# A Mamba, MoE and low-rank FFN layer: low-rank pairs multiplied out, one projection for B, C and dt

## The diff under test

U1 and V1 are multiplied into one 128 x 512 matrix once, in iteration 0, by TensorE; U2 and V2 into one 512 x 128 matrix. For this U1 and U2 are transposed on TensorE and ScalarE copies the results into SBUF. Stage F then has four products of 512 columns (up) and 16 products of 128 columns (down), and the bias b2, split into three bfloat16 terms, is added by a product with ones. In stage A one product pair gives 128 rows: three copies of B, one of C, and dt; C is no longer carried in three copies. The dt product reads its rows from there. Units of many steps differ.

```diff
-    "F_T": 0, "F_P": 1, "F_H0": 2, "C_out": 5, "F_H1": 3, "F_H2": 4, "F_H3": 6, "C_T": 7, "C_router": 8, "C_rank": 10, "F_Q": 12, "A_T": 13, "A_xi0": 15, "A_xi1": 17, "A_z0": 18, "A_z1": 20, "F_out": 19, "A_dt": 21, "A_BC": 22, "A_dd0": 23, "A_dd1": 25,
+    "F_T": 0, "F_H0": 2, "F_H1": 3, "F_H2": 5, "C_out": 4, "F_H3": 6, "C_T": 7, "C_router": 8, "C_rank": 10, "F_out": 13, "A_T": 11, "A_xi0": 16, "A_xi1": 18, "A_z0": 20, "A_z1": 21, "A_BC": 23, "A_dd0": 24, "A_dd1": 25,
...
-    "C_last": 0, "C_gate": 2, "B_init": 3, "C_squares": 5, "C_norm": 8, "C_route": 10, "C_choose": 11, "C_expo": 17, "C_slots": 12, "C_weigh": 21, "C_scatter": 13, "E_gather": 21, "E_stats": 29, "F_act": 8, "F_norm": 28, "A_load": 7, "A_squares": 9, "A_norm": 9, "A_silu": 22, "A_one": 22, "A_gate": 22, "A_split": 24, "A_soft": 27, "A_delta": 29, "A_dx": 29, "C_store": 28, "C_rows": 29,
+    "C_last": 0, "C_gate": 2, "B_init": 3, "C_squares": 5, "C_norm": 5, "C_route": 10, "C_choose": 11, "C_expo": 13, "C_slots": 12, "C_weigh": 24, "C_scatter": 12, "E_gather": 21, "E_stats": 29, "F_act": 8, "F_norm": 21, "A_load": 10, "A_squares": 9, "A_norm": 9, "A_silu": 21, "A_one": 22, "A_gate": 22, "A_split": 24, "A_soft": 27, "A_delta": 29, "A_dx": 29, "C_store": 28, "C_rows": 29,
...
-        w_bc = sb("w_bc", [P, NH, 3, 2 * NS])
-        w_dt = sb("w_dt", [R, DI])
+        w_proj = sb("w_proj", [P, NH, 4 * NS + R])
+        w_dt = sb("w_dt", [P, DI])
...
+        w_ffn1 = sb("w_ffn1", [P, FFN])
+        w_ffn2 = sb("w_ffn2", [P, NQ, D])
+        b2_rest = sb("b2_rest", [3, D])
+        b2_terms = sb("b2_terms", [3, D], BF16)
+        b2_ones = sb("b2_ones", [3, P], BF16)
...
-                if k == TAKE["F_P"]:
-                    take("F_P", s, p_ffn[:, :], misc[0:RANK, :])
...
-                if k == TAKE["F_Q"]:
-                    take("F_Q", s, q_ffn[0:RANK, :], misc[0:RANK, :])
...
-                if k == TAKE["A_dt"]:
-                    take("A_dt", s, dt_in[:, :], misc[0:R, :])
...
-                    take("A_BC", s, bc_full, misc[0:3 * 2 * NS, :])
+                    take("A_BC", s, projected, misc[:, :])
                     act.wait_ge(misc_taken, s.misc("A_BC") + 1)
 
                     wait(act, b_filled, s.count("A", NS, -NS))
-                    act.activation(bc[q][:, :], bc_full, ACT.Copy).then_inc(bc_ready, 1)
+                    act.activation(bc[q][:, :], projected[0:3 * NS, :], ACT.Copy).then_inc(bc_ready, 1)
...
+                    if s.i0 == 0 and k == 15:
+                        act.wait_ge(u_turned, 1)
+                        act.activation(u1T[:, :], up_bank[0:RANK, 0:P], ACT.Copy).then_inc(u_kept, 1)
+                        act.activation(u2T[:, :, :].rearrange("p q n -> p (q n)"), g_bank[0:RANK, :], ACT.Copy).then_inc(u_kept, 1)
+                    if s.i0 == 0 and k == 17:
+                        act.wait_ge(folded, 1)
+                        act.activation(w_ffn1[:, :], up_bank[:, :], ACT.Copy).then_inc(w_ffn_ready, 1)
+                        act.activation(w_ffn2[:, :, :].rearrange("p q n -> p (q n)"), g_bank[:, :], ACT.Copy).then_inc(w_ffn_ready, 1)
...
+            def turn_low_rank():
+
+                pe.wait_ge(ffn_weights, 16 * N_FFN)
+                pe.transpose(up_bank[0:RANK, 0:P], w_u1[:, :], ident[:, :])
+                for f in range(NQ):
+                    last = pe.transpose(g_bank[0:RANK, f * P:(f + 1) * P], w_u2[:, f, :], ident[:, :])
+                last.then_inc(u_turned, 1)
+
+            def fold_low_rank():
+
+                pe.wait_ge(u_kept, 2)
+                pe.matmul(up_bank[:, :], u1T[:, :], w_v1[:, :], start=True, stop=True)
+                for f in range(NQ):
+                    last = pe.matmul(g_bank[:, f * P:(f + 1) * P], u2T[:, f, :], w_v2[:, :], start=True, stop=True)
+                last.then_inc(folded, 1)
+
+            def down_ffn(part):
+
+                for j in (2 * part, 2 * part + 1):
+                    for f in range(NQ):
+                        last = pe.matmul(misc_tok[:, j, :], h_ffn[:, f, j * P:(j + 1) * P], w_ffn2[:, f, :],
+                                         start=False, stop=(j == NJ - 1 and f == NQ - 1))
+                return last
...
+                    if s.i0 == 0 and k == 14:
+                        turn_low_rank()
+                    if s.i0 == 0 and k == 16:
+                        fold_low_rank()
...
-                        if k == MISC["F_P"]:
-                            bank_free("F_P", s)
-                            pe.matmul(misc[0:RANK, :], w_u1[:, :], x1T, start=True, stop=True).then_inc(misc_filled, 1)
                         for f in range(NQ):
                             if k == MISC[f"F_H{f}"]:
                                 bank_free(f"F_H{f}", s)
-                                pe.matmul(misc[:, :], w_v1[:, f * P:(f + 1) * P], p_ffn[:, :], start=True,
+                                pe.matmul(misc[:, :], w_ffn1[:, f * P:(f + 1) * P], x1T, start=True,
                                           stop=True).then_inc(misc_filled, 1)
-                        if k == MISC["F_Q"] - 1:
-                            bank_free("F_Q", s)
+                        if k == MISC["F_out"] - 1:
+                            bank_free("F_out", s)
+                            pe.matmul(misc_tok, b2_ones[:, :], b2_terms[:, :].unsqueeze(1).to_broadcast([3, NJ, D]),
+                                      start=True, stop=False)
                             pe.wait_ge(h_act, s.count("F", 1, 1))
-                            for f in range(2):
-                                pe.matmul(misc[0:RANK, :], w_u2[:, f, :], h_ffn[:, f, :], start=(f == 0), stop=False)
-                        if k == MISC["F_Q"]:
-                            for f in range(2, NQ):
-                                last = pe.matmul(misc[0:RANK, :], w_u2[:, f, :], h_ffn[:, f, :], start=False,
-                                                 stop=(f == NQ - 1))
-                            last.then_inc(misc_filled, 1)
-                    if s.has("F") and k == MISC["F_out"]:
-                        bank_free("F_out", s)
-                        for j in range(NJ):
-                            last = pe.matmul(misc_tok[:, j, :], q_ffn[:, j * P:(j + 1) * P], w_v2[:, :],
-                                             start=True, stop=True)
-                        last.then_inc(misc_filled, 1)
+                            down_ffn(0)
+                        if k == MISC["F_out"]:
+                            down_ffn(1).then_inc(misc_filled, 1)
...
-                        if k == MISC["A_dt"]:
-                            bank_free("A_dt", s)
+                        if k == MISC["A_BC"]:
+                            bank_free("A_BC", s)
                             pe.wait_ge(act_x_ready, s.count("A", NH, NH))
                             for half in range(NH):
-                                last = pe.matmul(misc[0:R, :], w_x[:, half, 0:R], act_x[:, half, :],
-                                                 start=(half == 0), stop=(half == NH - 1))
-                            last.then_inc(misc_filled, 1)
-                        if k == MISC["A_BC"]:
-                            bank_free("A_BC", s)
-                            for half in range(NH):
-                                last = pe.matmul(misc[0:3 * 2 * NS, :], w_bc[:, half, :, :], act_x[:, half, :],
+                                last = pe.matmul(misc[:, :], w_proj[:, half, :], act_x[:, half, :],
                                                  start=(half == 0), stop=(half == NH - 1))
                             last.then_inc(misc_filled, 1)
                         for half in range(NH):
                             if k == MISC[f"A_dd{half}"]:
                                 bank_free(f"A_dd{half}", s)
-                                pe.matmul(misc[:, :], w_dt[:, half * P:(half + 1) * P], dt_in[:, :], start=True,
+                                pe.matmul(misc[:, :], w_dt[P - R:P, half * P:(half + 1) * P], projected[P - R:P, :], start=True,
...
+            def split_b2():
+
+                dve.wait_ge(b2_loaded, 16)
+                dve.tensor_copy(b2_terms[:, :], b2_rest[:, :]).then_inc(b2_step, 1)
+                dve.wait_ge(b2_step, 1)
+                dve.tensor_tensor(out=b2_rest[:, :], in0=b2_rest[:, :], in1=b2_terms[:, :], op=ALU.subtract).then_inc(b2_step, 1)
+                dve.wait_ge(b2_step, 2)
+                dve.tensor_copy(b2_terms[0:2, :], b2_rest[0:2, :]).then_inc(b2_step, 1)
+                dve.wait_ge(b2_step, 3)
+                dve.tensor_tensor(out=b2_rest[0:1, :], in0=b2_rest[0:1, :], in1=b2_terms[0:1, :],
+                                  op=ALU.subtract).then_inc(b2_step, 1)
+                dve.wait_ge(b2_step, 4)
+                dve.tensor_copy(b2_terms[0:1, :], b2_rest[0:1, :]).then_inc(b2_step, 1)
...
-                    dve.tensor_tensor(out=bc_rest, in0=bc_full, in1=bc[q][:, :], op=ALU.subtract).then_inc(rest_ready, 1)
```

(53 more changed lines are left out.)

## The computation

```python
# in the Mamba block
dbc = xi @ x_proj_w                      # xi: 256 wide
delta = softplus(dbc[..., :64] @ dt_proj_w + dt_proj_b)
Bm = dbc[..., 64:80]
Cm = dbc[..., 80:]
# per state n of 16: h = exp(d_t * A) * h + (d_t * x_t) * B_t ; y = sum_n h * C_t
...
# the network
P = x @ U1                               # 128 -> 32
H = gelu(P @ V1 + b1)                    # 32 -> 512
Q = H @ U2                               # 512 -> 32
ffn = Q @ V2 + b2                        # 32 -> 128
```

## The kernel as it stood

| | before |
|---|---|
| median of 3 runs | 1144.79 us (1143.98 to 1148.12) |
| profiled execution, its own time | 1150.26 us |
| span of the profiled execution | 1148.5 us |
| PE (TensorE) busy | 930.6 us, 81% |
| DVE (VectorE) busy | 825.6 us, 72% |
| POOL (GpSimd) busy | 597.4 us, 52% |
| ACT (ScalarE) busy | 526.5 us, 46% |

### Profiler output for the unedited kernel

The page is one execution under the profiler, slowest core; times in us unless marked ns, Lnnn a source line. Parts: engine busy times, 40 slices in busy tenths (PEclk is TensorE's granted clock), DMA queues, the critical chain, the costliest instruction groups (busy, mean ns, idle before and its releaser), DMA issues. The chain is left out here.

```text
span 1148.5 us, 14852 instructions
## 1 busy us (share of the span) xinstructions
PE 930.6 (81%) x4488; PEld 579.8 (50%) x4488; DVE 825.6 (72%) x1257; ACT 526.5 (46%) x1159; POOL 597.4 (52%) x593
## 2 busy tenths in 40 slices
PE   2458677988989999899989998998899778778714
PEld 1123233566555656565556556654656456666601
DVE  2198987988898888878997889788879872432210
ACT  1534633645464646564556456554555324223301
POOL 1164757545666477646864776476655651240051
PEclk9779879989999999999999989999999999878956
DMA  4111113546454554554554446445544554464300
GB/s 122 38 46 56 56 46 103 184 159 207 170 185 143 168 180 138 171 175 163 169 179 148 142 159 204 127 150 174 190 160 145 209 151 132 142 208 142 120 27 10
DMA packets 81537, 160.73 MB, mean 140 GB/s; under 512 B 12337, under 2 KB 55442, under 8 KB 81458
## 3 DMA queue, kind: packets, MB, share of 16 engines
q1 hardware_dynamic: 77362, 151.38, 39.8%
q0 software_dynamic: 4096, 8.40, 2.5%
HBM read 143.35 MB, written 16.38 MB: 139 GB/s over the span
## 5 line engine op out<-in xcount | busy, mean ns | idle before, releaser
L557 POOL TENSOR_TENSOR hc<-h,c_rows 128x512 f32<-128x512 f32 x256 | 324.3, 1282 | 232.9 <-DVE h L1016 167.1
L1016 DVE TENSOR_TENSOR_SCAN h<-decay,carry,bank 128x512 f32<-128x512 f32 x256 | 327.7, 1280 | 25.3 <-ACT decay L587 0.5
L836 PE MATMUL bank<-hc,ident 128*128 128x512 f32 x512 | 268.8, 626 | 7.5 <-POOL hc L557 7.5
L1008 DVE TENSOR_TENSOR bank<-dx,bank 128x512 f32<-128x512 f32 x256 | 177.1, 692 | 14.8 <-PE bank L773 6.2
L587 ACT ACTIVATE decay<-delta,a_neg 128x512 f32<-128x512 f32 x256 | 169.3, 711 | 3.7 <-DVE delta L1198 3.5
L792 PEld LDWEIGHTS bank<-xsT,w_tile 128*128 128x128 f32 x960 | 128.1, 205 | 84.8 <-issue 77.3
L1025 DVE SCALAR_TENSOR_TENSOR th_gate<-th_gate,bank 128x512 f32<-128x512 f32 x120 | 81.3, 677 | 119.7 <-ACT th_gate L619 119.6
L792 PE MATMUL bank<-xsT,w_tile 128*128 128x128 f32 x960 | 143.8, 297 | 23.7 <-DVE th_gate L1025 11.5
L596 ACT ACTIVATE xsT<-bank,w_rms 128x128 f32<-128x128 f32 x120 | 44.1, 367 | 207.5 <-PE bank L783 207.5
L803 PE MATMUL bank<-xsT,w_tile 128*128 128x128 f32 x960 | 136.7, 289 | 0.0
L836 PEld LDWEIGHTS bank<-hc,ident 128*128 128x128 f32 x512 | 90.7, 200 | 89.2 <-issue 64.3
(11 more groups left out here) (160 smaller groups left out, 1020.6 us busy)
## 6 DMA issues: line engine op xcount, KB each, us to landing
w_tile<-in_L_attn_experts SPq DMA_DIRECT2D x120, 768.0 KB, 4.5
c_rows<-c_dram SPq DMA_DIRECT2D x64, 512.0 KB, 5.4
xs<-xs_dram SPq DMA_DIRECT2D x120, 64.0 KB, 4.1
ys_dram<-ys SPq DMA_DIRECT2D x120, 64.0 KB, 4.2
x_in<-in_L_attn_hidden_states SPq DMA_DIRECT2D x8, 256.0 KB, 3.1
out<-y_out SPq DMA_DIRECT2D x8, 256.0 KB, 5.4
xs_dram<-h SPq DMA_DIRECT2D x2, 960.0 KB, 6.4
xs_dram<-hn,slot POOLq DMA_INDIRECT x64
```

Of the source, the lines that this page charges most:

```text
L557: pool.tensor_tensor(out=hc[:, total % NC_BUF, half, :], in0=h[:, total % NHB, half, :], in1=c_rows[:, m % 2, n % 2 * T:(n % 2 + 1) * T], ...
L836: add = pe.matmul(state_bank[half][:, :], ident[:, :], hc[:, s.count(stage, NS, n) % NC_BUF, half, :], start=False, stop=(n == NS - 1))
L1008: dve.tensor_tensor(out=u_bank[:, :], in0=dx[q][:, half, :], in1=b_bank[:, :], op=ALU.mult).then_inc(u_ready, 1)
L1016: dve.tensor_tensor_scan(out=h[:, s.count("B", NS, n) % NHB, half, :], data0=decay[:, n % ND, half, :], data1=u_bank[:, :], initial=carry[ ...
```

## A guess before measuring

The prediction took TensorE to bound the chunk, VectorE close behind. Its terms, 10 (steady chunks) + 2 (first chunk) + 6 (end) - 1.5, gave about 17 us of 1144.8: 1128 us, range 1114 to 1140.

## On the chip

Run time went down by 4.0%.

| | before | after |
|---|---|---|
| median | 1145.98 us (4 runs, 1143.98 to 1148.12) | 1100.24 us (4 runs, 1096.04 to 1101.90) |
| ratio | | 0.9595, 95% interval 0.9559 to 0.9631 |
| span of the profiled execution | 1148.5 us | 1100.1 us |
| PE / DVE / POOL / ACT busy | 930.6 / 825.6 / 597.4 / 526.5 us | 907.4 / 819.3 / 597.2 / 514.3 us |

The kernel is 45.7 us faster, far more than the 17 us forecast. TensorE's busy time fell by 23.2 us, the span by 48.4: the other 25.2 us are time in which TensorE had stood idle.

A forecast was written before the change was run, and what follows sets the result against it.

The forecast's parts named there:

- TensorE is the engine that bounds the chunk: Steady state: of about 115 us per chunk TensorE computes 106.6 and VectorE 100.0, so TensorE bounds it, VectorE close behind.
- TensorE loses 2.9 us per chunk: Steady chunk: TensorE loses 1.9 us in stage A and about 1.0 us in stage F, of 115 us.
- I count about two thirds, some 10 us: Five full chunks and the half-filled ones: about two thirds of TensorE's saving counted, as VectorE loses nothing; some 10 us.
- The dt products: Stage A: two dt products per chunk go, four instructions of 0.95 us each making two products, 1.9 us.
- VectorE loses nothing: Steady chunk: VectorE's work does not shrink, so only about two thirds of TensorE's saving is counted.
- The first chunk, 2 us: Start of the kernel: the first chunk passes one product pair less on a slow clock, perhaps 2 us more gain.
- turning and folding the weights: One-time cost, with splitting b2, of 1 to 2 us, while chunk 0 has free TensorE time.
- The end gives 6 us: End of the kernel: shorter stage F on the chain and the normalization cleared from the last gathers give 6 us.
- The last stage F: End: U1 step (1.93 us, copy about 0.6) goes; 16 products replace U2, its copy and V2, about 1 us less.
- the normalization between the last gathers: End: last-but-one chunk's normalization, three GpSimd steps of about 1.05 us, finishes before the gathers with F_out at 13; 3 us.
- The strongest way to the other side: B, C, dt copy and split meet in one unit; VectorE waits some 3 us more per chunk; 1152 us; slower 0.04.

## Afterwards

### Why the prediction was right in its direction and wrong in its size

The main cause of the measured 46 us is the moved units (the places of the steps in an iteration), with about 30 us; the two computations in the units of before bring about 16. With both computations in the old units the kernel took 1127.2 us (ratio 0.9857 to the kernel before), with the units of stage A and of the output products moved as well 1119.4 (0.9779), with all units moved 1100.2 (0.9595). Putting only the output products back from unit 13 to 19, all in one unit, raised it to 1126.4 (0.9844). So no set of moves short of the full one gave the gain; the units of stage C and of the other steps were not moved alone. Multiplying the pairs out alone, which also lets the output leave seven units earlier, gave 1123.6 us (0.9820); of the 21.9 us by which its span was shorter, 17.3 came behind the last iteration that holds the scan, where the last chunk passes stages C to F. The full iterations below are the four between GpSimd's product dx of the fourth and of the eighth chunk. The moves worked through waits: TensorE's idle time over the four full iterations went from 37.3 us before to 43.2 with the computations alone and to 32.5 with all units moved.

- "TensorE is the engine that bounds the chunk": it has the most work, 110.2 us of a 119.5 us iteration before and 106.6 of 114.7 after. The 115 us that the forecast gave a chunk were the length of the stretch that was read, not of an iteration. TensorE's 9.3 us of idle time per iteration were not priced, and part of the gain lay there.
- "TensorE loses 2.9 us per chunk": a little low by the prices of the products that went and came, about 3.5 us. The busy time over the four full iterations fell by 10.4 us with both computations in the old units, 2.6 each, which is close, but its parts do not add up: 12.2 us less with the pairs alone folded, 4.2 more with the single projection alone. Stretches at a lower clock lengthen the other products: before, a group of eight tile instructions took 1.92 us in the stretch behind a 1.78 us wait, at a mean granted clock of 0.68, and 1.06 us at 1.00. So that the busy time came out this near is partly luck.
- "I count about two thirds, some 10 us": the step that failed. With the computations alone the four iterations became 4.4 us shorter; with the units, 19.4, which is more than the work removed. The forecast put the moved units at nothing in these iterations, without a reason. In the old units the freed work turned into waits: TensorE stood idle 43.2 us in four iterations instead of 37.3. In the new ones it stood idle 32.5. Even the 4.4 us are uncertain: the two iterations before that ran at a clock of 0.99 and 1.00 took 118.5 us, as with the computations (118.4).
- The dt products, 1.9 us per chunk and more than half of the work removed: worth nothing by themselves. With the single projection alone the kernel took 1143.2 us against 1142.8. The dt product behind it waited longer for ScalarE's copy, 13.2 us over four iterations instead of 10.0; that takes up 3.2 of the 7.6 us, and where the rest went is open.
- "VectorE loses nothing": by its instructions yes. But its product act_x took up to 3.71 us before and 0.85 at most in the four iterations after, and its split of B 1.68 and 0.68. Before, the two iterations with the long act_x took 118.5 us and the two without 120.2 and 120.9. Taking its delay away in three kernels with 3.0 to 3.9 us of it, by an operand of zeros in PSUM, changed their time by nothing measurable (1125.2 against 1126.4 us, 1129.6 against 1127.2, 1122.8 against 1122.2), so this went along with the gain and did not cause it alone.
- "The first chunk, 2 us": right by the trace, the first dx began at 52.9 instead of 54.9 us; by the fourth only 0.4 us were left. A cost of turning and folding the weights, forecast at 1 to 2 us, does not show there.
- "The end gives 6 us": a term mis-sized nearly five times. The pieces behind the full iterations gave 28.6 us. The last stage F gave 4.7 where about 3.5 were forecast, and the normalization between the last gathers did go. But it was not worth 3 us: with the output back at unit 19, and so the normalization between the gathers, the piece with the last gather took 70.8 us, against 70.1 with both computations in the old units and the output at 12, where it is not. What was missed are the two iterations before the last: with the pairs folded alone they became 5.4 and 7.9 us shorter. In the first of them the same tile products took 51.3 instead of 56.1 us at a mean granted clock of 0.90 instead of 0.87, and stage F's 8.6 instead of 10.8. The units of stage C and of the other steps together took another 5.6 us off it.
- The strongest way to the other side, VectorE waiting for the split that now meets its copy in one unit: it did not come. VectorE waited 7.3 us for it in four iterations before, and the wait is not in the list after.

Open is which unit decides, and why an iteration took 117.7 to 118.9 us in every kernel with the pairs folded but the full one (114.7). Two differences stand out between the full one and the kernel that lacks only the units of stage C and of the other steps: the wait for expert weights (7.5 us in four iterations, none listed after) and the long act_x. Together they are not enough. With the output products late and act_x reading zeros from PSUM, no wait for weights is listed and act_x took 0.69 us at most, and an iteration still took 117.9 us; there VectorE waited 18.2 us over four iterations for the late products, and the DMA queue 48.1 us for the output that it stores. Neither the scatter's unit nor the normalization's nor the store's was moved alone.

### What to carry to other kernels

In a pipeline of ordered streams, work taken from the busiest engine is worth what its idle time does in answer: look at busy and idle time of one iteration, and ask of each removed step what its successor waits for. Here 1.9 us per chunk taken out ahead of a product that waits anyway brought nothing. A single remedy of one wait can show nothing where several stand in a row, so cut a kernel at landmarks and compare pieces, and test the units of a schedule as a set before they are called neutral. Read the granted clock beside the busy time of each piece, since a stretch at the lower clock looks like more work. Read the drained end as a part of its own: 28% of the span gave 28.6 of 48.4 us.

### What the runs showed of the hardware

A VectorE product with both operands in SBUF, 0.67 us when alone, took 3.85 us when started while GpSimd ran four such products back to back, and 5.80 us when started just ahead of four of them:

```profile
533.10 5.80 DVE L1217 SCALAR_TENSOR_TENSOR act_x<-work 128x512 f32<-128x512 f32 x1
```

```profile
533.41 4.94 POOL L562 TENSOR_TENSOR hc<-h,c_rows 128x512 f32<-128x512 f32 x4
```

(the kernel with the units of A moved alone: 533.10 to 538.90, GpSimd to 538.35). So it waited out several GpSimd instructions, not one. After, the same product met the same row at nearly the same distance and came through, and GpSimd's row took 5.40 us instead of 4.94:

```profile
533.04 0.84 DVE L1217 SCALAR_TENSOR_TENSOR act_x<-work 128x512 f32<-128x512 f32 x1
533.29 5.40 POOL L562 TENSOR_TENSOR hc<-h,c_rows 128x512 f32<-128x512 f32 x4
```

The recorded starts, 0.31 and 0.25 us ahead of the row, do not tell which side wins. At both of them GpSimd was still in the instruction before (an indirect DMA until 533.38, a product of y_out until 533.34), and what decided was not isolated. With one operand in PSUM all 16 took 0.66 to 0.69 us. The Trainium skill states in "SBUF — State Buffer", section "Who interferes with whom", that a VectorE instruction with two SBUF inputs contends with a GpSimd instruction that reads SBUF, and that the port pair they share is an exclusive lock. By that rule the traces agree, and they add that the block lasted through a row of GpSimd instructions.
